# Byte-addressed row DMAs, loads issued by ScalarE's queue, and row-by-row gathering in every fourth group of a GNN layer

### What is the reference?

```python
def gnn(x, src, dst):                      # x: 100000 x 128 f32; src, dst: 25000, sorted by dst
    h = relu(concat([x[src], x[dst]], -1) @ msg_w1 + msg_b1)
    message = h @ msg_w2 + msg_b2
    messages = segment_sum(message, dst, num_segments=100000)
    u = relu(concat([x, messages], -1) @ upd_w1 + upd_b1)
    return u @ upd_w2 + upd_b2
out = layernorm(x + gnn(x, src, dst), eps=1e-5)
```

### What does the change do?

The table of row numbers is multiplied by 512 on VectorE, so that it holds byte offsets, and a row's DMA takes its address in a byte view of x or of the output. The column gathered row by row is taken in every fourth group from 4 to 44 (11 groups for 7), 32 rows a step. The loads of x from group 3 on, and all loads of the flags, are issued from ScalarE's queue, between the bias of the messages and the fourth ReLU of the step.

```diff
-BY_ROW_STEPS = (24, 20, 24, 20, 20, 20)
-BY_ROW_LAST = 42
+BY_ROW_STEPS = (32, 32, 32, 32)
+BY_ROW_FIRST, BY_ROW_LAST = 4, 44
...
+    ROW = 4 * D
+    x_bytes, out_bytes = (rows.rearrange("n f -> (n f)").bitcast(U8) for rows in (x, out))
...
@@ scatter_last_rows
-                eng.dma_start(out[bass.ds(i, 1), :], edge_z[first + p:first + p + 1, g % EDGE_RING, QUAD - 1, :],
+                eng.dma_start(out_bytes[bass.ds(i, ROW)].rearrange("(a f) -> a f", a=1),
+                              edge_z[first + p:first + p + 1, g % EDGE_RING, QUAD - 1, :].bitcast(U8),
                               bounds_check="skip_entire_dma").then_inc(done, 16)
...
@@ sync engine: load_numbers, rows_by_row
-                    list_rows[c % P:c % P + 1, c // P, what, first:first + n], engines=[mybir.EngineType.SP],
-                    min_val=0, max_val=N - 1, ...)
+                    list_at[c % P:c % P + 1, c // P, what, first:first + n], engines=[mybir.EngineType.SP],
+                    min_val=0, max_val=ROW * (N - 1), ...)
-                    sp.dma_start(to[first + p:first + p + 1, :], x[bass.ds(i, 1), :]).then_inc(done, 16)
+                    sp.dma_start(to[first + p:first + p + 1, :].bitcast(U8),
+                                 x_bytes[bass.ds(i, ROW)].rearrange("(a f) -> a f", a=1)).then_inc(done, 16)
...
@@ sync engine: its program
-            sp.wait_ge(goes_on_out, 16)
-            load_same(0)
             load_x(2)
-            sp.wait_ge(lists_in, 16 * 6)
+            sp.wait_ge(list_at_made, 2)
             rows = numbers_of(0)
             for t in range(STEPS + 2):
-                if has_nodes(t + 3):
-                    load_x(t + 3)
-                if (t + 1) % 2 == 0 and 2 <= t + 1 < GROUPS:
-                    load_same(t + 1)
                 gather_by_row(rows)
                 if has_nodes(t - 2):
                     normed(t - 2)
...
@@ ScalarE: step(t); load_x and load_same moved here, with their waits
                 if edges:
                     message_bias(t)
+                if t == 0:
+                    act.wait_ge(goes_on_out, 16)
+                    load_same(0)
+                if has_nodes(t + 3):
+                    load_x(t + 3)
+                if (t + 1) % 2 == 0 and 2 <= t + 1 < GROUPS:
+                    load_same(t + 1)
                 if nodes:
                     node_relu(t, 3)
...
@@ VectorE
+            def make_list_at():
+                dve.wait_ge(lists_f, 2)
+                for k, n in ((0, P), (1, REST)):
+                    dve.tensor_scalar(list_at[0:n, k, :, :], list_rows_f[0:n, k, SRC:DST + 1, :], float(ROW), None, ALU.mult).then_inc(list_at_made, 1)
...
             make_tables()
+            make_list_at()
             for t in range(STEPS):
```

More of the change, by code:

```diff
@@ L12 @@
 I32 = mybir.dt.int32
+U8 = mybir.dt.uint8
 P = 128
@@ L59, in gnn_resnorm @@
     assert 0 < REST_ROWS <= 2 * BY_ROW_STEPS[1] and sum(BY_ROW_STEPS) == P
-    BY_ROW = [g for g in range(len(BY_ROW_STEPS), BY_ROW_LAST + 1, len(BY_ROW_STEPS))]
-    assert BY_ROW[-1] <= BY_ROW_LAST and BY_ROW_LAST + 4 < GROUPS - 1
+    BY_ROW = [g for g in range(BY_ROW_FIRST, BY_ROW_LAST + 1, len(BY_ROW_STEPS))]
+    assert BY_ROW_FIRST >= len(BY_ROW_STEPS) and BY_ROW_LAST + 4 <= GROUPS
     assert E % SPLIT == 0 and N < FAR
+    ROW = 4 * D
+    x_bytes, out_bytes = (rows.rearrange("n f -> (n f)").bitcast(U8) for rows in (x, out))
     src_pad = nc.dram_tensor("src_pad", [E_PAD], I32).ap()
@@ L143, in gnn_resnorm @@
         list_rows_f = sb("list_rows_f", [P, 2, 3, P])
+        list_at = sb("list_at", [P, 2, 2, P], I32)
         out_rows = sb("out_rows", [REST, P], I32)
-        same_rows_f = sb("same_rows_f", [REST, P])
+        same_rows_f, out_rows_f = sb("same_rows_f", [REST, P]), sb("out_rows_f", [REST, P])
         node_xT = sb("node_xT", [P, 2, 2, W], F32R)
@@ L209, in gnn_resnorm @@
         src_by_row, rest_by_row = sems("src_by_row", 2), sem("rest_by_row")
-        same_rows_made, out_rows_made, sp_scattered, act_scattered = (
-            sem(n) for n in ("same_rows_made", "out_rows_made", "sp_scattered", "act_scattered"))
+        list_at_made, same_rows_made, out_rows_f_made, out_rows_made, sp_scattered, act_scattered = (
+            sem(n) for n in ("list_at_made", "same_rows_made", "out_rows_f_made", "out_rows_made", "sp_scattered",
+                             "act_scattered"))
         turned, turn_copied = sem("turned"), sem("turn_copied")
@@ L262, in scatter_last_rows @@
                 out_rows[c % P:c % P + 1, first:first + n], engines=[kind],
-                min_val=0, max_val=N - 1, skip_runtime_bounds_check_because="what lies outside of the output is skipped")
+                min_val=0, max_val=ROW * (N - 1), skip_runtime_bounds_check_because="what lies outside of the output is skipped")
             eng.wait_ge(dve_normed, g + 2)
@@ L285, in load_x @@
                 sp.dma_start(node_x[:, q], rows).then_inc(x_in[q], 16)
[L287 to L292, removed]
             def normed(t):
@@ L311, in load_numbers @@
                 _, index = nc.values_load_multi_w_load_instructions(
-                    list_rows[c % P:c % P + 1, c // P, what, first:first + n], engines=[mybir.EngineType.SP],
-                    min_val=0, max_val=N - 1, skip_runtime_bounds_check_because="it is the number of a row of x")
+                    list_at[c % P:c % P + 1, c // P, what, first:first + n], engines=[mybir.EngineType.SP],
+                    min_val=0, max_val=ROW * (N - 1), skip_runtime_bounds_check_because="a row of x begins there")
                 return index
@@ L585, in copy_turned, with load_x, load_same @@
                 act.activation(to, turned_ps[:, place % 2, :], ACT.Copy).then_inc(turn_copied, 1)
+            def load_x(t):
+                q = t % RING
+                if t >= RING:
+                    act.wait_ge(z_done, out_place[t - RING, 3] + 1)
+                rows = x[first_node(t):first_node(t) + NODES, :].rearrange("(p j) f -> p j f", j=ROWS)
+                act.dma_start(node_x[:, q], rows).then_inc(x_in[q], 16)
+            def load_same(g):
+                q, n = g % RING, min(2, GROUPS - g)
+                wait(act, sum_done, g - RING + 2)
+                row = goes_on[EDGES * g:EDGES * (g + n)].rearrange("(a w) -> a w", a=1).partition_broadcast(P)
+                act.dma_start(same[:, q:q + n, :].rearrange("p g w -> p (g w)"), row).then_inc(same_in[q // 2], 16)
             def node_relu(t, k):
@@ L844, in make_out_rows @@
                 dve.wait_ge(same_rows_made, 1)
-                dve.scalar_tensor_tensor(out_rows[:, :], same_rows_f[:, :], float(FAR), last[:, DST, :], ALU.mult, ALU.add).then_inc(out_rows_made, 1)
+                dve.scalar_tensor_tensor(out_rows_f[:, :], same_rows_f[:, :], float(FAR), last[:, DST, :], ALU.mult, ALU.add).then_inc(out_rows_f_made, 1)
+                dve.wait_ge(out_rows_f_made, 1)
+                dve.tensor_scalar(out_rows[:, :], out_rows_f[:, :], float(ROW), None, ALU.mult).then_inc(out_rows_made, 1)
+            def make_list_at():
+                dve.wait_ge(lists_f, 2)
+                for k, n in ((0, P), (1, REST)):
+                    dve.tensor_scalar(list_at[0:n, k, :, :], list_rows_f[0:n, k, SRC:DST + 1, :], float(ROW), None, ALU.mult).then_inc(list_at_made, 1)
             def mark_sums():
```

### What did one profiled run look like?

One profiled execution on the slowest core, in us unless ns is written; L12 is line 12 of the kernel. 1 busy time (PEld: TensorE's weight loads), 2 busy tenths in 40 slices (PEclk: granted clock), 3 DMA queues, 4 the chain that ended last, 5 costly groups with the idle time before them and its releaser, 6 DMA issues. The chain is left out here.

```text
span 738.6 us, 17776 instructions
## 1 busy us (share of the span) xinstructions
PE 697.9 (94%) x4521; PEld 581.6 (79%) x4521; DVE 686.0 (93%) x1507; ACT 652.9 (88%) x1429; POOL 557.0 (75%) x589
## 2 busy tenths in 40 slices
PE   1999999999999999999999999999999999999960
PEld 1788888888888888888888888888888888888840
DVE  4799999999999999999999999999999999999961
ACT  1699999999999999999999999999999999999971
POOL 6777777777777777777777777777777777777776
PEclk9999999999999999999999999999999999999995
DMA  5755675665665665675575666576476566563332
GB/s 157 250 171 178 203 260 183 226 231 192 219 230 185 229 225 179 215 244 180 195 251 194 206 228 205 167 253 222 165 241 221 177 233 234 169 239 115 130 137 99
DMA packets 43069, 148.44 MB, mean 201 GB/s; under 512 B 15275, under 2 KB 18030, under 8 KB 30425
## 3 DMA queue, kind: packets, MB, share of 16 engines
q1 hardware_dynamic: 22323, 110.88, 41.2%
q0 software_dynamic: 18496, 36.40, 18.1%
q10 hardware_dynamic: 2148, 0.02, 0.2%
HBM read 84.71 MB, written 64.25 MB: 202 GB/s over the span
## 5 line engine op out<-in xcount | busy, mean ns | idle before, releaser
L611 ACT ACTIVATE node_z<-node_z,shift,scale 128x128 f32<-128x128 f32 x735 | 303.3, 489 | 0.0
L949 POOL DMA_INDIRECT out<-edge_z,out_t x195 | 190.7, 978 | 60.0 <-issue 58.6
L923 POOL DMA_INDIRECT dst_x<-in_x,dst_t x187 | 177.3, 948 | 57.1 <-issue 54.6
L923 POOL DMA_INDIRECT src_x<-in_x,src_t x180 | 171.7, 954 | 54.9 <-issue 51.9
L480 PEld LDWEIGHTS out_ps<-w_out,node_u 128*128 128x128 f32 x1568 | 206.7, 192 | 6.8 <-ACT node_u L593 0.7
L480 PE MATMUL out_ps<-w_out,node_u 128*128 128x128 f32 x1568 | 206.8, 275 | 0.1
L718 DVE BATCH_NORM_STATS2 stats<-node_z 128x6 f32<-128x256 f32 x392 | 149.8, 424 | 1.8
L697 DVE TENSOR_TENSOR node_xT<-turned_ps,node_xT 128x512 fp32r<-128x512 f32 x196 | 134.5, 686 | 9.1 <-ACT node_xT L585 2.6
L593 ACT ACTIVATE node_u<-pre_ps,b_u 128x512 f32<-128x512 f32 x196 | 133.9, 683 | 4.2 <-PE pre_ps L448 4.0
L713 DVE TENSOR_TENSOR node_z<-out_ps,node_x 128x512 f32<-128x512 f32 x196 | 133.2, 680 | 2.3 <-PE out_ps L480 2.2
L585 ACT ACTIVATE node_xT<-turned_ps 128x512 fp32r<-128x512 f32 x196 | 115.1, 587 | 7.3 <-PE turned_ps L440 7.3
(11 more groups left out here) (97 smaller groups left out, 968.6 us busy)
## 6 DMA issues: line engine op xcount, KB each, us to landing
node_x<-in_x SPq DMA_DIRECT2D x49, 1024.0 KB
out<-node_z SPq DMA_DIRECT2D x48, 1024.0 KB
src_x<-in_x SPq DMA_DIRECT2D x936, 0.5 KB
same<-goes_on SPq DMA_DIRECT2D x24, 256.0 KB
out<-edge_z,out_t POOLq DMA_INDIRECT x195
dst_x<-in_x,dst_t POOLq DMA_INDIRECT x187
src_x<-in_x,src_t POOLq DMA_INDIRECT x180
out<-node_z SPq DMA_DIRECT2D x1, 832.0 KB
```

The source lines that it names most:

```text
L611: scaled = act.activation(z, z, ACT.Identity, bias=shift[:, t % 2, b:b + 1], scale=scale[:, t % 2, b:b + 1])
L923: pool.indirect_dma_start(to[:, j, :], None, x[:, :], bass.IndirectOffsetOnAxis(ap=index[:, c + j:c + j + 1], axis=0)).then_inc(done, 16)
L949: pool.indirect_dma_start(out[:, :], bass.IndirectOffsetOnAxis(ap=index[:, j:j + 1], axis=0), rows[:, j, :], None, bounds_check=N - 1, oob ...
```

### What were the times without the change?

| what | value |
|---|---|
| time, median of 3 runs | 739.28 us (738.67 to 740.59) |
| time of the profiled execution | 740.22 us |
| span of its trace | 738.6 us |
| PE busy | 697.9 us (94%) |
| DVE busy | 686.0 us (93%) |
| ACT busy | 652.9 us (88%) |
| POOL busy | 557.0 us (75%) |
| POOL idle between indirect DMAs, marked "issue", three largest entries | 58.6 + 57.1 + 53.7 us |
| indirect DMAs: scatter, dst gather, src gather | 195, 187, 180 |
| one-row loads on the sync engine's queue | 936 |
| a DVE subtraction of 128x512, mean | 0.686 us |

### What did the forecast say?

It took the gapless TensorE in the middle and GpSimd's indirect DMAs, meeting at the end, to bound the kernel. 739.3 + 0.5 (ScalarE) + 0.5 (VectorE) = 740.3, forecast as 740.0 us, range 737.5 to 745.

### Did it help?

Run time went up by 3.8%.

| | before | after |
|---|---|---|
| time, median of 6 runs | 738.65 us (737.87 to 740.59) | 766.22 us (764.98 to 770.70) |
| ratio after / before, 95% interval | | 1.0378 (1.0351 to 1.0406) |
| span of the profiled execution | 738.6 us | 763.4 us |
| PE / DVE / ACT / POOL busy | 697.9 / 686.0 / 652.9 / 557.0 us | 700.1 / 687.5 / 654.6 / 552.1 us |
| one-row loads on the sync engine's queue | 936 | 1448 |

The kernel became 27.6 us slower. The engines did the same work, so the added time is idle time.

What follows compares the result with a forecast made beforehand.

Steps and rivals of the forecast that it cites:

- Fewer indirect DMAs on GpSimd bring nothing, because its last scatters wait for the last store.: GpSimd at the kernel's end: four fewer indirect DMAs, 5.1 us, gain nothing; last store lands near 727.1 us.
- At 0.34 us the sum is 13.7 and it fits.: Sync engine's step: 32 row issues, 2.4 us table read and 0.4 store total 13.7 us, within a compute step.
- The term for the rows: Sync engine's step: issuing 32 rows, at 0.34 us each if byte offsets spare register work, 0.40 otherwise.
- The limit it was held against: Compute step in the middle of the kernel, some 14.3 us, which the sync engine's step had to fit.
- The rival: the saving fails, 1.4 us x 44 steps, less some 20 us of slack in the rings.: Sync engine's rows: saving fails, 62 us less some 20 slack, about 780 us; slower as a whole given 0.30.
- ScalarE's new issues overlap its activations and cost 0.5 us in all.: ScalarE's queue: x and flag loads add about 0.7 us a step, almost all hidden; 0.5 us on the whole.
- Two multiplications on VectorE cost 0.5 us at the start.: VectorE ahead of step 0: two multiplications, narrower than its 0.69 us subtraction, cost perhaps 0.5 us once.

### Why was the prediction wrong?

The main cause of the 766.22 us, against 738.65 before, is the sync engine's instruction queue. With 32 one-row loads a step it needs 14.72 us for a step that compute does in 14.07, so the stores of finished blocks fell behind, and VectorE, which may not overwrite a block before it is stored, stood still for them (18.5 us in 8 waits). ScalarE's late ReLU (6.8 us in 8 steps) is in the 27.6 us too; what it costs beside the stores was not measured apart. Four runs show it. With 20 to 24 rows a step again, and all else of the change kept, VectorE waited for no store and the kernel took 751.41 us. With the table read and the address move of each row taken out (one-row loads of fixed rows, as many and as large) the kernel took 741.71 us in one run. With the loads of x and of the flags put back on the sync engine its step grew to 15.61 us and the kernel took 801.08 in one run. With the store issued ahead of the table read, which then took 4.28 us for 2.1, the step was 15.52 us and the kernel took 792.21.

The forecast was 740.0 us, 737.5 to 745. Point by point:

- **Fewer indirect DMAs on GpSimd bring nothing, because its last scatters wait for the last store.** Right in its outcome: in the kernel with fixed rows GpSimd did four fewer of them and sat idle 5.05 and 3.60 us at the end, with no gain in the time. The profile names a store for the second of these only.
- **"At 0.34 us the sum is 13.7 and it fits."** This is the step that failed. The 0.34 us a row, which no row of the kernel before gave, came close for an undisturbed row: 0.32 us measured, for 0.40 before. The table read was put at 2.4 us and took 2.1. The term for the rows was mis-sized: 32 x 0.34 = 10.9 us, where 12.2 were measured, gaps included. What it left out is the hold behind a store: in the step looked at, two rows took 0.98 and 0.87 us to issue instead of 0.23, 1.4 us more. So the queue's step is 14.72 us on average and not 13.7. The limit it was held against, a step of some 14.3 us, was too long as well: compute takes 14.07. The hold is in the trace of the kernel before too, but only at the start. There an x load stands between a store and the rows, and from 168 us on the queue waited so long for it (87.0 us in 37 times in all) that the first row began 3.0 us or more behind the store. By taking the x loads off this queue the change put the rows straight behind the store in every step. The queue of the kernel before, 24 rows 1.0 us behind a store and 24 rows 3.6 us behind one:

```profile
102.79 0.37 SPq L308 DMA_DIRECT2D out<-node_z  x1
103.21 0.42 SPq L285 DMA_DIRECT2D node_x<-in_x  x1
103.82 11.16 SPq L318 DMA_DIRECT2D src_x<-in_x  x24
...
295.45 0.38 SPq L308 DMA_DIRECT2D out<-node_z  x1
298.50 0.37 SPq L285 DMA_DIRECT2D node_x<-in_x  x1
299.05 9.77 SPq L318 DMA_DIRECT2D src_x<-in_x  x24
```

The first took 1.4 us more, as much as the held rows of the kernel after. An x load stands right ahead of the rows in both; what differs is the distance to the store.

- **The rival: the saving fails, 1.4 us x 44 steps, less some 20 us of slack in the rings.** Its condition did not come, for the saving on a quiet row was there in full. Its consequence did: the queue's step was over the compute step, by 0.65 us and not 1.4. Its slack was not there: 44 x 0.65 = 28.6 us, and 27.6 were lost. The queue spent 36.7 us on its first 96 rows and table reads. Its store at 82.03 us was 4.2 us behind the same store of the kernel before (77.86), the next, at 96.83, was 6.8 us behind (90.08), and VectorE's first wait for a store ended at 105.59 us.
- **ScalarE's new issues overlap its activations and cost 0.5 us in all.** Right for the x load, wrong for the flag load. With the old 20 to 24 rows a step, and all else of the change kept, the kernel took 751.41 us; with the flag loads alone moved back to the sync engine as well, 738.69. In the first of these two the flag load right behind the x load held ScalarE's queue 1.28 us (median), and the activation before it runs only 0.65, so the next ReLU began 0.9 us late in 22 steps. The two costs do not add: in the changed kernel itself this idle time is 6.8 us in 8 steps, and in the one with fixed rows 10.0 us in 20.
- **Two multiplications on VectorE cost 0.5 us at the start.** The kernel that keeps them, at 738.69 us, measures the same as the kernel before, so they cost nothing that can be seen.

The Trainium skill, "DMA: Bandwidth & Descriptors", section "Issuing engines are not separate DMA queues", says that issuing from several engines saves only the sequencer's time to initiate a DMA, "which is usually small relative to the DMA itself". For a 1 MB load of x the trace agrees: 0.34 us to issue, and 7.3 us (median) from issue to landing. What counted here was the issuing time summed over a step: 32 one-row loads took 11.7 us in the step looked at, where compute takes 14.07. The Trainium skill, "DMA: Bandwidth & Descriptors", section "Latency and other measured facts", puts the floor of a `tensor_load` at about 600 ns. The read of the table is above it: one of 32 values took 2.1 us, and 4.28 us behind a store.

### What carries over to other kernels?

Add up a queue engine's step as you would a compute engine's: every issue, every register read, and the hold behind a large transfer; and compare it with the compute step, not with the span. Near that limit 0.65 us a step is the whole result, and slack in the buffers may be gone early: here VectorE met a late store at 105.59 of 763.4 us. When an instruction is taken out of a queue, look at what then stands directly behind a large transfer. When loads go to the queue of a compute engine, look at what its sequencer must dispatch next: here an issue of 0.44 us was hidden behind an activation of 0.64 us, and one of 1.24 us was not.

### What did the runs show of the hardware that was not expected?

- A register read of 32 numbers from a table took 2.1 us (median of 37), and 4.28 us (2.69 to 6.42) when the queue had just issued a 1 MB store; one of 20 to 24 numbers took 1.42 us (median) in the kernel that kept the change but for the rows a step.
- One-row DMAs with a byte offset were issued every 0.32 us in a quiet stretch, against 0.40 with a row index, whose queue has one more register instruction for each row (37 ns). Behind a 1 MB store single ones took about 1 us (0.98 and 0.87 in the step looked at, 1.79 the longest of all in the kernel after). The hold goes with the store and not with the x load on the other queue: in the kernel with fixed rows a row 1.1 us behind the store took 1.04 us although the x load had been issued 12.5 us before.
- The issue of the flag load, a row spread to 128 partitions, took 0.33 to 1.49 us on ScalarE's queue behind a 1 MB load, with medians of 0.45, 0.84 and 1.28 us in the kernel after, in the one with fixed rows and in the one with 20 to 24 rows a step, which differ only in what the sync engine does beside it. On the sync engine's queue, without an x load ahead of it, it took 0.36 us. It was long (1.21 to 1.37 us) wherever a store had been issued 1.0 to 1.7 us before on the other queue, in 5 steps of the kernel after and in 21 of the one with 20 to 24 rows a step, and short (0.44 or 0.45 us) where the store went out 0.1 to 0.5 us before; that the store is the reason was not tried.
